# Twenty-one constants loaded once into SBUF, the input in eight pieces, a paced GpSimd, and more weight buffers

## The diff under test

Twenty-one constants get tiles that live through the whole program; they are loaded in the first block, and every stage takes the tile instead of a DRAM address and a load of its own. The averaging matrix is issued first, then the input in eight pieces with a semaphore each, then the other twenty constants. The first layer norm waits for each piece ahead of its matmul and for all constants ahead of the last. In the second attention GpSimd's expert splitting and its scatters are spread over the steps by waits on ScalarE's exponentials. `slot_experts` gets three buffers for split weights (two before) and splits at step 1 of an expert's eight instead of step 4. `sorted_experts` gets six weight buffers (four before) and fetches three spans ahead instead of two.

```diff
@@ program
         with nc.Block() as block:
             @block.sync
             def _(eng):
-                eng.dma_start(res_t[:, :], d["x"]).then_inc(x_in, 16)
-                eng.wait_ge(x_in, 16)
+                eng.dma_start(kept["avg"][:, :], d["avg"]).then_inc(avg_in, 16)
+                for c in range(CH):
+                    at = slice(c * BANK, (c + 1) * BANK)
+                    eng.dma_start(res_t[:, at], d["x"][:, at]).then_inc(x_in[c], 16)
+                for n in kept:
+                    if n != "avg":
+                        eng.dma_start(kept[n][tuple(slice(None) for _ in d[n].shape)], d[n]).then_inc(kept_in, 16)
@@ layer_norm (the other stages alike)
-                eng.dma_start(avg[:, :], avg_d).then_inc(const_in, 16)
-                eng.dma_start(ident[:, :], ident_d).then_inc(const_in, 16)
...
-                eng.wait_ge(const_in, CONSTS)
                 for c in range(CH + LAG):
                     if c < CH:
                         if c >= 4:
                             eng.wait_ge(centred, c - 3)
+                        for landed, count in arrived[c] if arrived else ():
+                            eng.wait_ge(landed, count)
@@ small_attention, gpsimd: split, split_weights and scatter have the bodies that stood in line before
+                split(0)
+                for e in range(ALL):
+                    b, k = e // (EV * GROUPS), e % (EV * GROUPS)
+                    if k == EV + 6 and b + 1 < B:
+                        split(b + 1)
+                    if 28 <= e < 82 and e % 6 == 4:
+                        eng.wait_ge(exp_done, HEADS * e)
+                        split_weights((e - 28) // 6)
+                    if e >= 88 and e % 2 == 0 and e < 88 + 2 * 2 * NT:
+                        eng.wait_ge(exp_done, HEADS * e)
+                        scatter((e - 88) // 2)
                 eng.wait_ge(split_out, 16 * (EXPERTS + 1))
@@ slot_experts
-    HB, HR, RING, XR = 3, 8, 4, 3
+    HB, HR, RING, XR, WB = 3, 8, 4, 3, 3
...
-                        if step % (J * PER) == J and s // PER + 1 < E:
+                        if step % (J * PER) == 1 and s // PER + 1 < E:
                             split(s // PER + 1)
...
-                    if step % (J * PER) == J and e + 1 < E:
+                    if step % (J * PER) == 1 and e + 1 < E:
                         split(e + 1)
@@ sorted_experts
-    HB, HR, SR, WR, XR = 3, 8, 6, 4, 3
+    HB, HR, SR, WR, XR = 3, 8, 6, 6, 3
...
-                    s = span_at(step, 0, -2)
+                    s = span_at(step, 0, -3)
                     if WR <= s <= SORTED:
                         fetch(s)
```

More of the change, by code:

```diff
@@ L59, in wait, with layer_norm @@
         eng.wait_ge(self.sem, rnd * len(self.names) + self.place[name])
-def layer_norm(nc, stage, res_t, xn_t, avg_d, ident_d, bias_d):
+def layer_norm(nc, stage, res_t, xn_t, avg, ident, bias, arrived=()):
     LAG = 2
@@ L98, in layer_norm @@
         with nc.Block() as block:
-            @block.sync
-            def _(eng):
-                eng.dma_start(avg[:, :], avg_d).then_inc(const_in, 16)
-                eng.dma_start(ident[:, :], ident_d).then_inc(const_in, 16)
-                if bias_d is not None:
-                    eng.dma_start(bias[:, :], bias_d).then_inc(const_in, 16)
-                eng.wait_ge(const_in, CONSTS)
             @block.tensor
             def _(eng):
-                eng.wait_ge(const_in, CONSTS)
                 for c in range(CH + LAG):
@@ L147, in _ @@
                 eng.tensor_scalar(std[:, :], var[:, :], 1e-5, None, ALU.add).then_inc(eps_added, 1)
-                if bias_d is not None:
-                    eng.wait_ge(const_in, CONSTS)
+                if bias is not None:
                     eng.wait_ge(centred, CH)
@@ L168, in layer_norm, with wide_attention @@
         pl.close()
-def wide_attention(nc, stage, res_t, xn_t, w_d, w_out_d, ident_d, consts_d, scale, eps, clears, cleared):
+def wide_attention(nc, stage, res_t, xn_t, w_d, w_out_d, ident, rowmask, scale, eps, clears, cleared):
     GROUPS, DH = 8, 64
@@ L263, in wide_attention @@
         o_read = pl.sem("o_read")
-        CONSTS = 16 * 3
+        CONSTS = 16
         STACK = 16 * 12
@@ L534, in wide_attention, with small_attention @@
         pl.close()
-def small_attention(nc, stage, res_t, xn_t, w_d, w_out_d, ident_d, consts_d, rope_d, w_moe_d, b_moe_d, split_d, split_out,
+def small_attention(nc, stage, res_t, xn_t, w, wo, ident, less, rope, w_moe_d, b_moe_d, split_d, split_out,
                     rows, slot_of, slots_d, cleared, cleared_count, scattered, w_e_in, b_e_in):
@@ L852, in _, with split @@
                     eng.memset(v[:, r, :, :, :], 1.0).then_inc(v_filled, 1)
-                for b in range(B):
+                halves = w_parts[:, 0:8 * P].bitcast(F16)
+                def split(b):
                     for c in range(2):
@@ L858, in _ @@
                         eng.tensor_tensor(low[:, c, :], whole[:, c, :], high[:, c, :], ALU.subtract).then_inc(low_done, 1)
[L859 to L878, removed]
@@ new lines, in split_weights @@
+                def split_weights(x):
+                    if x:
+                        eng.wait_ge(split_out, 16 * x)
+                    eng.dma_start(w_e[:, :], w_moe_d[x, :, :, :].rearrange("p a b -> p (a b)")).then_inc(w_e_in, 16)
+                    eng.dma_start(w_parts[:, 8 * P:W_ROW], b_moe_d[x, :, :]).then_inc(b_e_in, 16)
+                    eng.wait_ge(w_e_in, 16 * (x + 1))
+                    eng.tensor_copy(halves[:, 0:8 * P], w_e[:, :]).then_inc(w_e_high, 1)
+                    eng.wait_ge(w_e_high, x + 1)
+                    eng.tensor_tensor(halves[:, 8 * P:16 * P], w_e[:, :], halves[:, 0:8 * P], ALU.subtract).then_inc(w_e_low, 1)
+                    eng.wait_ge(w_e_low, x + 1)
+                    eng.wait_ge(b_e_in, 16 * (x + 1))
+                    eng.dma_start(split_d[x * P:(x + 1) * P, :], w_parts[:, :]).then_inc(split_out, 16)
@@ new lines, in scatter @@
+                def scatter(i):
+                    if i == 0:
+                        eng.wait_ge(cleared, cleared_count)
+                    j, t = i // NT, i % NT
+                    eng.indirect_dma_start(slots_d, bass.IndirectOffsetOnAxis(slot_of[:, j, t:t + 1], 0),
+                                           rows[:, j, t, :], None).then_inc(scattered, 16)
+                split(0)
[9 more added lines that the diff above has]
+                        scatter((e - 88) // 2)
@@ L879, in _, with whole_attention @@
                 eng.wait_ge(split_out, 16 * (EXPERTS + 1))
         pl.close()
-def whole_attention(nc, stage, res_t, xn_t, xp_t, w_d, bias_d, ident_d):
+def whole_attention(nc, stage, res_t, xn_t, xp_t, w, bias, ident):
     qts = N // P
@@ L955, in whole_attention @@
         with nc.Block() as block:
[L956 to L961, removed]
             @block.tensor
             def _(eng):
-                eng.wait_ge(const_in, 48)
                 for job in order:
@@ L1083, in whole_attention, with linear_attention @@
         pl.close()
-def linear_attention(nc, stage, res_t, xn_t, w_d, w_out_d, mask_d, ident_d, eps, rows, slot_of, slots_d, cleared, cleared_count, scattered):
+def linear_attention(nc, stage, res_t, xn_t, w_d, w_out_d, mask, ident, eps, rows, slot_of, slots_d, cleared, cleared_count, scattered):
     PAIRS, DH = 8, 64
@@ L1349, in linear_attention, with route @@
         pl.close()
-def route(nc, stage, x_t, w_d, bias_d, tri_d, ident_d, gates_d, E, top, norm_eps, squash, extra, extra_value, capacity):
+def route(nc, stage, x_t, w, bias, tri, ident, gates_d, E, top, norm_eps, squash, extra, extra_value, capacity):
     EX = E + extra
@@ L1402, in route @@
             marked = pl.sem("marked")
-        CONSTS = 16 * (2 + (bias_d is not None) + bool(capacity))
         exp_in = pl.sem("exp_in")
@@ L1409, in _ @@
             def _(eng):
[L1410 to L1415, removed]
                 eng.wait_ge(turned_free, CH)
@@ L1541, in route, with mixing_and_experts @@
         pl.close()
-def mixing_and_experts(nc, stage, res_t, xn_t, d, gates_d, w_d):
+def mixing_and_experts(nc, stage, res_t, xn_t, d, gates_d, w_d, ident, w_route):
     GROUPS = 4
@@ L2326, in experts, with dispatch @@
         pl.close()
-def dispatch(nc, stage, xn_t, w_d, tri_d, ident_d, dest_d, base_d, rows, slot_of, norm_eps, sort_d, w_row):
+def dispatch(nc, stage, xn_t, w, tri, ident, dest, base, rows, slot_of, norm_eps, sort, w_row):
     E = EXPERTS
@@ L2335, in dispatch @@
         pl = Place(nc, ctx, stage)
[L2336 to L2339, removed]
-        base = pl.sb("base", [P, E])
+        sorted_base = pl.sb("sorted_base", [P, E])
         score = pl.sb("score", [P, NT, E])
@@ L2373, in dispatch @@
         copied = pl.sem("copied")
-        CONSTS = 16 * 5
         with nc.Block() as block:
-            @block.sync
-            def _(eng):
-                eng.dma_start(w[:, :], w_d).then_inc(const_in, 16)
```

(63 more changed lines are left out.)

71 lines of the change are left out of this document (6 added, 65 removed).

## What the kernel has to compute

```python
x = L0_attn_x
xn = _layernorm(x, axis=-1)
x = x + _L0_attn_ref(xn, ...) + _L0_ffn_ref(xn, ...)   # 16 heads of 64; one-head attention, then 8 dense experts
xn = _layernorm(x, axis=-1)
x = x + _L1_attn_ref(xn, ...) + _L1_ffn_ref(xn, ...)   # 16 heads of 8 with rotation; top-2 of 8 experts and a shared one
xn = _layernorm(x, axis=-1)
x = x + _L2_attn_ref(xn, ...) + _L2_ffn_ref(xn, ...)   # linear attention; top-2 of 8 experts with capacity
xn = _layernorm(x, axis=-1)
x = x + _L3_attn_ref(xn, ...) + _L3_ffn_ref(xn, ...)   # recurrent mixing; top-8 of 64 small experts
return x
```

## The kernel as it stood

| quantity | value |
|---|---|
| time, median of 3 runs | 4682.18 us (4678.21 to 4683.58) |
| time of the profiled execution | 4685.72 us |
| span of the profiled execution | 4683.9 us |
| TensorE matmul busy | 4062.0 us (87%) |
| VectorE busy | 3471.3 us (74%) |
| ScalarE busy | 2985.2 us (64%) |
| GpSimd busy | 2358.9 us (50%) |
| mean granted TensorE clock | 0.94 |

### One profiled run, no edit

The page is one execution under the profiler, slowest core; times in us unless marked ns, Lnnn a source line. Parts: engine busy times, 40 slices in busy tenths (PEclk is TensorE's granted clock), DMA queues, the critical chain, the costliest instruction groups (busy, mean ns, idle before and its releaser), DMA issues. The chain is left out here.

```text
span 4683.9 us, 88698 instructions
## 1 busy us (share of the span) xinstructions
PE 4062.0 (87%) x34698; PEld 2264.2 (48%) x34700; DVE 3471.3 (74%) x4781; ACT 2985.2 (64%) x4498; POOL 2358.9 (50%) x1443
## 2 busy tenths in 40 slices
PE   5999999999998889966787878895887778999998
PEld 2666666666675644431121211454776343434443
DVE  5888888888873467746989896664776637888888
ACT  2777777777774379923767677773564625655564
POOL 2888888888882023323320000541665526666665
PEclk7999999999999989976989998996999879999999
DMA  2212222122210011103110000430001224333442
GB/s 65 56 44 50 56 54 56 45 49 56 56 29 4 1 69 68 45 21 106 46 40 20 28 14 5 135 116 23 14 14 35 75 77 103 93 97 99 100 98 79
DMA packets 140989, 262.62 MB, mean 56 GB/s; under 512 B 24212, under 2 KB 74388, under 8 KB 138844
## 3 DMA queue, kind: packets, MB, share of 16 engines
q1 hardware_dynamic: 125156, 216.16, 17.4%
q0 software_dynamic: 15424, 40.89, 2.6%
HBM read 171.45 MB, written 49.76 MB: 47 GB/s over the span
## 5 line engine op out<-in xcount | busy, mean ns | idle before, releaser
L531 POOL TENSOR_TENSOR a_prob_low<-a_prob_whole,a_prob_high 128x1024 f16<-128x1024 f32 x512 | 1085.1, 2131 | 276.1 <-ACT a_prob_high L421 276.1
L505 DVE TENSOR_REDUCE a_part_max<-a_top 128x2 f32<-128x1024 f32 x512 | 626.0, 1223 | 218.3 <-PE a_top L332 212.3
L418 ACT ACTIVATE a_prob_whole<-a_score 128x1024 f32<-128x1024 f32 x512 | 525.4, 1026 | 332.0 <-PE a_score L321 320.1
L788 ACT ACTIVATE a_prob<-a_score 128x512 f32<-128x512 f32 x1024 | 533.0, 603 | 270.3 <-PE a_score L732 270.3
L821 DVE TENSOR_REDUCE a_part_max<-a_side 128x2 f32<-128x1024 f32 x512 | 595.0, 1218 | 87.9 <-PE a_side L703 87.9
L1976 POOL TENSOR_TENSOR m_scaled<-m_acted,m_gate 128x512 f32<-128x512 f32 x264 | 433.7, 1651 | 268.9 <-DVE m_acted L2094 200.6
L421 ACT ACTIVATE a_prob_high<-a_score 128x1024 f16<-128x1024 f32 x512 | 521.9, 1019 | 0.0
L320 PE MATMUL a_score<-a_qa,a_ka 128*128 128x256 f16 x2048 | 476.0, 273 | 0.0
L321 PE MATMUL a_score<-a_qb,a_kb 128*128 128x256 f16 x2048 | 475.7, 273 | 0.0
L387 PE MATMUL a_o_ps<-a_v,a_prob_high 128*128 128x65 f16 x4096 | 428.1, 193 | 6.2 <-POOL a_prob_low L531 3.4
L389 PE MATMUL a_o_ps<-a_v,a_prob_high 128*128 128x64 f16 x4096 | 426.9, 194 | 0.0
(11 more groups left out here) (439 smaller groups left out, 10373.2 us busy)
## 6 DMA issues: line engine op xcount, KB each, us to landing
m_gate<-gates SPq DMA_DIRECT2D x264, 256.0 KB, 5.1
a_ka<-a_nat_high_k SPq DMA_DIRECT2D x128, 128.0 KB, 2.4
e_gate<-gates SPq DMA_DIRECT2D x8, 2048.0 KB, 7.0
slots<-in_slots SPq DMA_DIRECT2D x19, 520.0 KB, 4.2
a_qa<-a_nat_high_q SPq DMA_DIRECT2D x64, 128.0 KB, 2.4
a_qa<-a_nat_low_q SPq DMA_DIRECT2D x64, 128.0 KB, 2.4
a_qb<-a_nat_high_q SPq DMA_DIRECT2D x64, 128.0 KB, 2.4
a_kb<-a_nat_low_k SPq DMA_DIRECT2D x64, 128.0 KB, 2.4
```

The costliest lines, as they stand in the source:

```text
L418: eng.activation(prob_whole[:, e % RING, :, :, :], score[:, e % 2, :, :, :], ACT.Exp, scale=scale)
L505: eng.tensor_reduce(part_max[:, i, c, :, qt % 4], top[:, :, :], AX.X, ALU.max).then_inc(max_done, 1)
L531: eng.tensor_tensor(prob_low[:, e % RING, :, :, :], prob_whole[:, e % RING, :, :, :], prob_high[:, e % RING, :, :, :], ALU.subtract).then_ ...
L788: eng.activation(prob[:, e % RING, h, :], score[:, step % SLOTS, :], ACT.Exp).then_inc(exp_done, 1)
```

## Forecast, written ahead of the run

With TensorE busy 87% of the span, the change could win only at stage boundaries and in TensorE's idle times inside stages. Terms: 33 - 3 + 20 + 4 + 3 = 57 us, so 4625 us, range 4597 to 4655.

## Timing with the edit

New time over old: 0.9837, so faster.

The changed kernel takes 4603.46 us (median of 8 runs, 4600.11 to 4612.10) against 4682.03 us for the kernel before (8 runs). The ratio is 0.9837, 95% interval 0.9827 to 0.9848: 78.6 us less. Its profiled execution took 4606.72 us, with a span of 4604.9 us at a mean granted TensorE clock of 0.947.

What follows compares the result with a forecast made beforehand.

Steps and rivals of the forecast that it cites:

- Two terms that did not come: Two more weight buffers in the sorted experts, 4 us, and less DMA traffic while the second attention starts, 3 us.
- The slot experts: Seven TensorE idle times at expert switches, 26.6 us: splitting three steps earlier into a third buffer should remove about 20 us.
- The waits at the stages' starts: At stage boundaries TensorE waits for constants fetched after the previous stage closed; keeping them in SBUF saves 33 us.
- the forecast for the constants: Constants in SBUF: 33 us saved at stage boundaries, less 3 us for a later first matmul.
- The later start: First block: SyncE issues 29 transfers at 0.45 us each, 13 us, so the first matmul comes some 3 us later.
- The fear of 1.53 us per issue: First block: issues take 1.53 us each, delaying the start some 32 us; part of a 4696 us case; slower 0.03.
- The sorted experts' buffers: Sorted experts: two more weight buffers save 4 us.
- The pacing: Second attention: spreading GpSimd's work should be nearly neutral, as TensorE's matmul rate was the same with and without scatters.
- a quieter start: Start of the second attention: less DMA traffic there may give 3 us.

## Review

### Why the prediction was right, and where its terms were off

The prediction, 4625 us with a range of 4597 to 4655 us, held: the kernel takes 4603.5 us, 78.6 us less than before against 57 us forecast. Two causes make nearly all of it. The larger is GpSimd's order in the slot experts: with that stage put back alone the kernel took 4644.1 us, 40.6 us more. The other is the constants kept in SBUF: alone on the kernel before they gave 35.0 us (26 to 39 us). The prediction held that the change could win only where TensorE stands idle; 23.4 us of the gain are matmuls that took less time at a higher clock. Two terms that did not come, 7 us in all, brought the forecast nearer to the measured time, and that is luck.

- **The slot experts, forecast at 20 us: mis-sized, and for half the wrong reason.** The prediction read seven idle times of up to 4.3 us before the hidden matmuls as waits for the next expert's split weights, and that was right: they summed to 26.6 us before and to 1.0 us after. What it left out is the clock. After such an idle time, read at one switch of the kernel with the third buffer alone, the next eight matmuls came every 0.43 us, and only then every 0.22 us. The 640 matmuls of the stage were busy 129.5 us before and 117.9 us after, so 11.6 us came on top, and the stage fell from 179.5 us to 144.6 us. It also credited the earlier split and the third buffer together. The third buffer alone left the kernel at 4644.8 us; two buffers with GpSimd's half of the split moved one step up, ahead of four scatters of some 1.27 us each, brought it to 4612.9 us. What delayed the weights was their place in GpSimd's order, not the number of buffers. The Trainium skill, page "TensorE: Matmul & The Clock Gate", section "What's actually happening", describes an idle default at 1.2 GHz that activity releases to 2.4 GHz; this case's trace agrees, with 0.43 us per matmul after an idle time of 4.35 us and 0.22 us later.

- **The waits at the stages' starts, forecast at 33 us: right.** TensorE's idle time ahead of the first matmuls of these stages fell from 69.2 to 35.6 us, 33.6 us less. The prediction took 4.6 us for the dispatch of layer 1, which became 4.9 us shorter, and 7 us for the second attention, where the first matmul came 5.3 us sooner in its block. Behind a shortened wait some clock came back in one place: the layer norm of layer 1 was granted 0.80 and 0.84 in the two kernels with loads and 0.88 in all six without, and took 31.4 and 31.0 us against 27.4 to 27.6 us; in the layer norm of layer 2 the clocks overlap (0.80 and 0.81 against 0.78 to 0.83). At the last stage the 3.3 us from its start to the first matmul vanished and its length stayed (838.1 and 837.9 us); as it varied from 835.6 to 840.4 us over the eight kernels, whether anything was won there is not shown. Less the later start, the forecast for the constants was 30 us, and alone they gave 35.0 us. In the profile of that kernel 9 us stand in the second attention behind its first exponential, in the clock, which no term of the sum held: its last steps took 17.5 us at 1.00 there, against 26.7 us at 0.51 before.

- **The later start, forecast at 3 us: right, with 3.6 us.** All engines leave the first block together, and SyncE's 29 issues, one every 0.47 us or so, last until 14.7 us. The fear of 1.53 us per issue did not come true; the eight pieces of the input took 3.74 us together. Landing the input in pieces won nothing that the trace shows: the first matmul was released by the end of the first block, at 15.3 us, and the last issue ended at 14.7 us.

- **The sorted experts' buffers, forecast at 4 us: not seen.** The stage became 2.2 us shorter, but with six buffers and the same code it took 214.7 to 219.2 us in five kernels, and with four buffers 217.3 us in the kernel before and 219.1 us with the constants alone.

- **The pacing, forecast as neutral, with 3 us for a quieter start: neutral, and the 3 us did not come.** From the start of the second attention to its first exponential 50.9 us passed before and 45.7 us after, 5.2 us less, which is the constants' wait; the first sixteen steps took 76.4 us with the weights being split and 76.4 us without. With GpSimd's old order put back alone the kernel took 4607.5 us and the attention 832.1 us against 831.6 us. The 15 us by which that attention became shorter are 5.2 us of constants, and for the rest a different course of the granted clock: its last steps, for one, took 26.7 us at 0.51 before and 22.6 us at 0.71 after, with the same instructions and GpSimd idle in both. Whether the constants brought that course about is not shown.

### What to carry to other kernels

Where an engine does two kinds of work in one order, look at what stands in front of the instruction that others wait for: moving one subtraction ahead of four scatters gave what a third buffer could not. Price an idle time of TensorE with the matmuls behind it; here 26 us of idle time cost another 12 us of matmuls at the low clock. Loads of constants at a stage's start cost TensorE 2.7 to 5.3 us of idle time per stage in this kernel, where all engines meet at a stage's end, and loading them once gave 35 us in all; but issues in a block that all engines leave together delay the start, here by 3.6 us for 29 issues.

### What the runs showed of the hardware

The granted clock within one stage of equal code took different courses in different executions. In the second attention the changed kernel was granted 0.51 over six of its 256 steps and 1.00 over the thirty-two steps of the first change of batch; the kernel with two buffers and GpSimd's subtraction one step up in the slot experts, which has the same code there, was granted 1.00 and 0.89, and the stage took 831.6 and 832.5 us. Two kernels whose attention began at 2076.2 and 2076.5 us showed the first course, three that began at 2077.7 to 2078.1 us the second; but one that began at 2079.5 us came close to the first again (0.56 and 1.00, 828.0 us), so the start alone does not sort them. What decides is open. The first layer norm, too, was granted 0.84 in one and 0.89 in five of the six kernels in which it has the same code. The Trainium skill, page "TensorE: Matmul & The Clock Gate", section "What's actually happening", says that the same kernel can spend more or fewer of its first matmuls at the low level from run to run; the first layer norms here agree.

VectorE's subtraction of 128 x 512 elements, 0.69 us in the median, took up to 3.36 us in the kernel before, where it met GpSimd's subtraction of 2.1 us (one began at 3670.00 us and ended at 3673.35 us, with GpSimd's from 3670.66 to 3672.80 us), and up to 3.04 us in the changed kernel, where ScalarE then waited six times for it, 6.2 us in all. The Trainium skill, page "SBUF — State Buffer", section "SBUF: two separate sides", says that VectorE and GpSimd share one pair of ports, which one instruction holds for its whole length; these durations agree.
